# Unused products of the unit matrix on TensorE in a two-layer vision tower: 8 or 20 in each shared expert tile of the passage, 8, 14 and 10 at three later places

## The chip, the core and the metric

One core of one Trainium2 chip runs the kernel. The time is device time in microseconds of one execution, and the smaller the better. All times below are in microseconds (us) from the start of the profiled execution unless they are marked ns.

## What is computed

The reference takes 32 images of 96 x 96 x 3, cuts each into 36 patches, adds a class token (37 tokens of width 192 per image) and sends them through two layers:

```python
h = tok_ref(x, W_proj, b_proj, cls_token, pos_embedding)          # 32 x 37 x 192
h = h + L0_attn(layernorm(h))       # linear attention, 12 heads of 16
h = h + L0_ffn(layernorm(h))        # one shared expert, and 2 of 8 routed experts by token
h = h + L1_attn(layernorm(h))       # softmax attention under a strided causal mask
h = h + L1_ffn(layernorm(h))        # router, half of the tokens by expert, MLP and attention inside
```

An expert is `silu(min(x @ W1, 10)) * clip(x @ W3, -10, 10) @ W2` with a hidden width of 768. A routed token's output is the weighted sum over its two experts.

## The kernel before

The order of the work on each engine is written out by hand; there is no scheduler. Five instruction streams run side by side and meet through semaphores. Semaphores are named by what they report: `M["clip"]` for instance counts the clipped tiles.

The tokens lie in 16 tiles of 128 rows (two images each, 64 rows per image), worked in 8 pairs ("duos"). The stages, in order of time:

- Embedding and first attention: 8 pairs. While they run, SyncE loads the expert weights, ScalarE and VectorE split them into two halves of float16 (`units`, L1250 on VectorE).
- The expert layer: 10 shared tiles and 26 routed tiles of 128 rows, numbered q = 0 to 35. Tiles 0 to 6 are shared (`SHARED_FIRST` = 7), tiles 7 to 32 routed, tiles 33 to 35 shared again. The text calls the stretch of tiles q = 2 to 6 the passage: while TensorE works on them, VectorE computes the routing (places, row table `rows_at`, expert of each tile), which the routed tiles need.
- Second attention: 8 pairs, `attention_step`, with GpSimd gathering the expert rows (`got`) of a coming pair.
- Second feed-forward layer: 8 pairs, `ffn_step`.

One tile of the expert layer on TensorE is `gate_up(q)` and, one tile later, `down(q)`. `gate_up` calls `first_layer(q, at, g, m)` four times, for halves g = 0, 1 and for gate (m = 0) and up (m = 1); each is 15 products of float16, 128 columns by 128 weights. Each call waits for the turned rows (`xt_in`) and for its bank: the gate bank is free when ScalarE's `silu` of the tile before has read it, the up bank when VectorE's clip (`upc`, L1353) has. `down(q)` is 18 products and waits for VectorE's `eh` (L1361).

A routed tile's weights are chosen at run time. Ahead of the first one TensorE's sequencer waits for `routed` and `stage_free`, loads a word of expert numbers and computes the addresses (`word_of`, `bytes_of`, `addresses`). The rows of a tile come by GpSimd's indirect DMA into `xg` (L444) and by SyncE's transposing DMA (L332) into `xt16`; for tile 7 and later the indirect DMA needs `rows_at`, which VectorE copies (L1495) after TensorE's 32 short products of `rows_by_place` (L733).

Behind `down(35)` TensorE waits for the weights of the second attention (`c1_in`) and for `xn` of pair 0, turns it (L541), computes value columns (L800, L804) and queries and keys (L779, L780) of pair 0, and then the same of pair 1. In the last attention step (pair 7) the order on TensorE is: output products of pair 6, transposes of the probabilities (L836), the router's spread (L861), weighted values (L847), transposes of `ao` (L541), output products of pair 7 (L554, L555), transposes of `yn` (L541), then queries, keys and values (L779 to L791) of the first `ffn_step`, and its scores (L827).

The tile `ident` is the unit matrix, 128 x 128, float32. `banks` is PSUM, 8 banks of 512 columns; `bank(j, n)` is bank 4j + n.

Of the kernel before, what the change touches and what calls it, by code (L numbers as in the profile page):

```python
# [13 lines left out]
P = 128  # L14
# [24 lines left out]
SHARED_FIRST = 7  # L39
# [40 lines left out]
def vit(nc, x_patches, tok_w, tok_pos, tok_onehot, tok_addrows, l0_qkv, l0_proj, ident_in, hmask17,  # L80
# [10 lines left out]
    with ExitStack() as ctx:  # L91
# [3 lines left out]
        banks = ctx.enter_context(nc.psum_tensor("banks", [P, 8, 512], F32))[:, :, :]  # L95
        keep = Place(nc, -(-nc.sbuf_base // 32) * 32)
        ident = keep.take("ident", [P, P])
# [437 lines left out]
        def _(pe):  # L535
            def turned_duo(src, b, d, j, ready, done):

                pe.wait_ge(ready, d + 1)
                for c in range(2):
                    for t in range(2):  # L540
                        mm = pe.transpose(bank(j, b)[:, (2 * c + t) * P:(2 * c + t + 1) * P], src[j][:, t, c * P:(c + 1) * P], ident)  # L541
                mm.then_inc(done, 1)
# [58 lines left out]
            def gate_logits(d, j, b):  # L601
# [2 lines left out]
                    mm = rows_by_weights(banks[:, b, 8 * t:8 * t + 8], gate_cols, j, P, t, w_g, slice(0, 8))  # L604
                mm.then_inc(A0["lg_mm"], 1)

            def column_bytes(part, g, m, f):
                return LAYER1 * part + 2 * (FFN * m + P * (3 * g + f))

# [3 lines left out]
            def addresses(at, f):  # L613

                for g, m in ((f // 3, 0), (f // 3, 1)):
                    for part in range(3):
                        pe.compute_val(at + (weights_at + column_bytes(part, g, m, f % 3) + LAST_COLUMN))

            def first_layer(q, at, g, m):

                b, free, done = ((1, "silu", "gate_mm"), (3, "clip", "up_mm"))[m]
                pe.wait_ge(xt_in[q % XTS], 16 * (q // XTS) + 16)
                if q > 0:

                    pe.wait_ge(M[free], 2 * q + g - 1)
                for f in range(3):
                    o = banks[:, b + g, P * f:P * f + P]
                    c0 = P * (3 * g + f)

                    for i, (part, x) in enumerate(((0, 0), (0, 2), (1, 0), (2, 1), (2, 3))):  # L630
                        if at is None:
                            w = w13s[part][:, m, c0:c0 + P]
                        else:
                            w = weights[:, bass.ds(at + column_bytes(part, g, m, f), 2 * P)].bitcast(F16)
                        mm = pe.matmul(o, w, xt16[q % XTS][:, x, :], start=(i == 0), stop=(i == 4))  # L635
                mm.then_inc(M[done], 1)

            def gate_up(q, at=None):
                for g in range(2):
                    for m in range(2):  # L640
                        first_layer(q, at, g, m)

            def down(q, at=None, coming=None):
                pe.wait_ge(M["lo"], 2 * q + 2)
# [92 lines left out]
            for q in range(2, SHARED_FIRST):  # L737
                if q == 3:
                    places()
                gate_up(q)  # L740
                if q == SHARED_FIRST - 2:
                    rows_by_place()
                down(q - 1)
# [11 lines left out]
            behind, at = None, bytes_of(word, 0)  # L755
            for f in range(6):
                addresses(at, f)
            for r in range(ROUTED_TILES):
                q = SHARED_FIRST + r
                gate_up(q, at)  # L760
                if r % GROUP == GROUP - 1 and r + 1 < ROUTED_TILES:

                    word = word_of(r // GROUP + 1)
                coming = bytes_of(word, r + 1) if r + 1 < ROUTED_TILES else None
                down(q - 1, behind, coming)
                behind, at = at, coming
            for q in range(ROUTED_END, MTILES):
                gate_up(q)
                down(q - 1, behind)
                behind = None  # L770
            down(MTILES - 1)

            def queries_keys(a, w, f0, k1, d, j, x_set):
                pe.wait_ge(x_set, d + 1)
# [97 lines left out]
            def attention_step(d, j, more, most):  # L872
                if 3 <= d < 6:
                    beta_rows(d, j, d - 3)
                if more:
                    value_columns(A1, w_l1, 2 * QK, 65, d + 1, 1 - j, A1["xt"])
                    if d > 0:
                        pe.wait_ge(A1["at"], d)
                    queries_keys(A1, w_l1, 0, 65, d + 1, 1 - j, A1["xt"])
                    if 4 <= d < 7:  # L880
                        pe.wait_ge(bw_added, d - 3)
                    value_rows(A1, d + 1, 1 - j)
                if not more:
                    out_projection(d - 1, 1 - j)
                turned_probs(A1, d, j)
                if not more:
                    spread_probs(0, 0)
                elif d > 0:
                    out_projection(d - 1, 1 - j)
                weighted_values(A1, d, j)  # L890
                if more:
                    scores(A1, d + 1, 1 - j)
                if most:
                    if d > 0:
                        pe.wait_ge(A1["h"], d)
                    turned_duo(xn, 0, d + 2, j, A1["xn"], A1["xt_mm"])
                turned_duo(ao, 2, d, j, A1["ao"], A1["at_mm"])

            def out_projection(d, j):
# [934 lines left out]
```

## Time and profile before

| | us |
|---|---|
| three timed executions | 618.17, 621.86, 623.46 |
| their median | 621.86 |
| the profiled execution, its time | 622.21 |
| its span, first to last instruction | 620.4 |
| TensorE products busy | 554.2 (89%) |
| VectorE busy | 441.7 (71%) |
| ScalarE busy | 280.3 (45%) |
| GpSimd busy | 119.0 (19%) |
| mean granted clock of TensorE | 0.951 of full |

The span leaves 1.8 us of the execution's time outside. The page gives for each engine a line of 40 slices of 15.5 us with the busy share in tenths, and a line PEclk with the clock that TensorE was granted. A row of the timeline gives start, duration, engine, line, operation, output and inputs, their size, the number of instructions merged, and in brackets the idle time of the engine before it and what ended it. The duration of a group of products holds a drain of about 0.17 us behind the last that the next group overlaps. A float32 product appears as two records. The granted clock is 1.0 at 2.4 GHz and 0.5 at 1.2 GHz; a window that holds both shows the mean.

### The profile page before, as it was taken

How to read it: one execution, taken by the hardware profiler on the slowest of the kernel's cores; microseconds unless marked ns; L12 is line 12 of the kernel's file. 1: busy time of each engine (PE TensorE's matmuls, PEld its weight loads, DVE VectorE, ACT ScalarE, POOL GpSimd, SP SyncE). 2: the span in 40 equal slices, each digit the busy share in tenths (PEclk: the TensorE clock that was granted, in tenths of full speed). 3: DMA queues.
4: the chain of work that ended last, by engine and by line, in shares of the span. 5: the costliest groups of instructions: out<-in, count | busy, mean ns of one | idle time of the engine just before them, and what ended most of it. 6: DMA issues, size and time to landing. Idle time of an engine off the chain costs nothing.

```text
span 620.4 us, 15561 instructions
## 1 busy us (share of the span) xinstructions
PE 554.2 (89%) x6167; PEld 514.3 (83%) x6167; DVE 441.7 (71%) x1150; ACT 280.3 (45%) x575; POOL 119.0 (19%) x149
## 2 busy tenths in 40 slices
PE   5799999887758999999999689998799999999995
PEld 4788889777657999999999578687688888988895
DVE  0289989867996766676666587999657776777651
ACT  0134554537532444444444455555244555455534
POOL 2121111302005212222203524542011001100100
PEclk9799999888888999999999789999679999999998
DMA  8257677664403273533322731210000000000000
GB/s 309 94 190 209 212 232 217 185 181 121 99 17 88 72 147 94 94 73 77 86 60 55 205 107 27 45 34 2 1 1 9 1 9 8 8 1 8 8 10 7
DMA packets 52658, 52.84 MB, mean 85 GB/s; under 512 B 33979, under 2 KB 42350, under 8 KB 52334
## 3 DMA queue, kind: packets, MB, share of 16 engines
q1 hardware_dynamic: 48046, 37.71, 22.2%
q0 software_dynamic: 4544, 14.16, 8.8%
q8 instruction: 50, 0.82, 0.5%
q14 instruction: 18, 0.15, 0.1%
HBM read 40.59 MB, written 6.55 MB: 76 GB/s over the span
## 4 chain that ended last, share of the span: by engine, by line
PE 50%; DVE 27%; DMA 6%; ACT 6%; issue 4%; DVEq 4%; POOL 2%; SPq 1%; ACTq 0%; POOLq 0%
PE banks L635 15%; PE banks L657 6%; DVE weights L1250 5%; PE banks L550 4%; PE banks L541 3%; DMA xt<-xg 2%; PE banks L779 2%; PE banks L790 2%; PE banks L929 2%; PE banks L791 2%; PE banks L780 2%; PE banks L930 2%; DVE yn L1644 2%; ACT weights L989 2%; DMA got<-moe_rows_out,gather_at 2%
## 5 line engine op out<-in xcount | busy, mean ns | idle before, releaser
L635 PE MATMUL banks<-xt,weights 128*128 128x128 f16 x1560 | 92.9, 221 | 2.7 <-DMA xt<-xg 2.7
L635 PEld LDWEIGHTS banks<-xt,weights 128*128 x1560 | 90.2, 99 | 3.2 <-DMA xt<-xg 3.2
L1353 DVE TENSOR_SCALAR upc<-banks 128x384 f32<-128x384 f32 x72 | 40.0, 556 | 40.6 <-PE banks L635 40.6
L996 ACT COPY xc<-banks 128x512 f32<-128x512 f32 x48 | 28.2, 586 | 80.8 <-PE banks L541 80.8
L444 POOL DMA_INDIRECT xg<-moe_rows_in,rows_at x36 | 38.2, 1062 | 133.3 <-DMA xt<-xg 87.9
L1056 ACT CAST eh<-h 128x384 f16<-128x384 f32 x72 | 36.4, 508 | 56.5 <-DVE h L1356 56.5
L1047 ACT ACTIVATE sil<-banks 128x384 f32<-128x384 f32 x72 | 34.9, 490 | 50.9 <-PE banks L635 50.8
L499 POOL TENSOR_TENSOR rs<-ve,neghalf 128x2 f32<-128x2 f32 x24 | 18.6, 777 | 180.3 <-DVE ve L1230 180.3
L635 PE MATMUL banks<-xt,w13s 128*128 128x128 f16 x600 | 40.4, 231 | 11.3 <-DVE upc L1353 7.6
L635 PEld LDWEIGHTS banks<-xt,w13s 128*128 128x128 f16 x600 | 38.3, 104 | 12.5 <-issue 8.7
L657 PE MATMUL banks<-weights,eh 128*128 x468 | 43.5, 246 | 0.1
L550 PE MATMUL banks<-w_tok,patches 128*128 128x192 f32 x192 | 40.8, 372 | 3.2 <-DMA patches<-x_patches_dram 3.2
L1361 DVE TENSOR_TENSOR eh<-h,eh 128x384 f16<-128x384 f32 x72 | 39.8, 555 | 3.7
L1356 DVE SCALAR_TENSOR_TENSOR h<-sil,upc 128x384 f32<-128x384 f32 x72 | 40.3, 560 | 2.5
L550 PEld LDWEIGHTS banks<-w_tok,patches 128*128 128x128 f32 x192 | 36.6, 218 | 4.8 <-issue 3.5
L657 PEld LDWEIGHTS banks<-weights,eh 128*128 128x128 f16 x468 | 36.6, 98 | 3.0 <-issue 0.8
L493 POOL DMA_INDIRECT got<-moe_rows_out,gather_at x32 | 31.9, 997 | 29.0 <-DMA moe_rows_out<-ysb 20.4
L958 PE MATMUL banks<-w_f2s,hid 128*128 128x192 f32 x192 | 33.3, 330 | 0.0
L541 PE MATMUL banks<-ident,xn 128*128 128x128 f32 x128 | 21.8, 296 | 12.2 <-DVE xn L1234 10.5
L958 PEld LDWEIGHTS banks<-w_f2s,hid 128*128 128x128 f32 x192 | 31.0, 190 | 0.9
L1133 ACT ACTIVATE kx<-banks,m_k 128x296 f32<-128x296 f32 x48 | 21.8, 510 | 20.6 <-PE banks L780 20.6
L1234 DVE TENSOR_SCALAR xn<-h,mv,rs 128x192 f32<-128x192 f32 (+1 forms) x64 | 22.4, 391 | 11.5 <-POOL rs L499 9.3
(233 smaller groups left out, 1235.3 us busy)
## 6 DMA issues: line engine op xcount, KB each, us to landing
stage<-moe_dram SPq DMA_DIRECT2D x28, 384.0 KB, 3.8
patches<-x_patches_dram POOLq DMA_DIRECT2D x16, 384.0 KB, 3.6
weights<-moe_dram SPq DMA_DIRECT2D x16, 288.0 KB, 4.6
moe_rows_out<-ysb SPq DMA_DIRECT2D x36, 96.0 KB, 2.1
weights<-moe_dram SPq DMA_DIRECT2D x8, 384.0 KB, 4.4
moe_rows_in<-rows SPq DMA_DIRECT2D x16, 96.0 KB, 2.9
w_f<-ffn_w_dram SPq DMA_DIRECT2D x1, 1536.0 KB, 10.5
w_f<-ffn_w_dram SPq DMA_DIRECT2D x1, 1484.0 KB, 7.4
```

Of the source, the lines that this page charges most:

```text
L444: pool.indirect_dma_start(out=xg[b], out_offset=None, in_=xs[0:2 * P * duos, :], in_offset=bass.IndirectOffsetOnAxis(ap=rows_at[:, q:q + 1 ...
L493: pool.indirect_dma_start(out=got[:, k, 2 * d + i, :], out_offset=None, in_=ys[0:ROUTED_TILES * P, :], in_offset=bass.IndirectOffsetOnAxis ...
L541: mm = pe.transpose(bank(j, b)[:, (2 * c + t) * P:(2 * c + t + 1) * P], src[j][:, t, c * P:(c + 1) * P], ident)
L550: mm = pe.matmul(bank(j, 0)[:, t * D:(t + 1) * D], patches[t][:, c, :], w_tok[:, c, :], start=(c == 0), stop=(c == 5))
L635: mm = pe.matmul(o, w, xt16[q % XTS][:, x, :], start=(i == 0), stop=(i == 4))
L657: mm = pe.matmul(o, eh[q % 2][:, hx, f, :], w, start=(f == 0 and i == 0), stop=(f == 5 and i == 2))
L958: pe.matmul(bank(j, 3 * t)[:, 0:D], hid[j][:, c, 2 * t:2 * t + 2, :].rearrange("p i s -> p (i s)"), w_f2s[:, c, :], start=(c == 0), stop=F ...
L1047: act.activation(sil[g], banks[:, 1 + g, 0:3 * P], ACT.Silu, scale=1 / (XSCALE * WSCALE)).then_inc(M["silu"], 1)
L1056: act.copy(eh[q % 2][:, 0, 3 * g:3 * g + 3, :].rearrange("p f n -> p (f n)"), h32[g]).then_inc(M["hi"], 1)
L1353: dve.tensor_scalar(upc[g], banks[:, 3 + g, 0:3 * P], LIMIT * XSCALE * WSCALE, -LIMIT * XSCALE * WSCALE, ALU.min, ALU.max).then_inc(M["cli ...
L1356: dve.scalar_tensor_tensor(h32[g], sil[g], SILU_LIMIT, upc[g], ALU.min, ALU.mult).then_inc(M["h"], 1)
L1361: dve.tensor_tensor(eh[q % 2][:, 1, 3 * g:3 * g + 3, :].rearrange("p f n -> p (f n)"), h32[g], eh[q % 2][:, 0, 3 * g:3 * g + 3, :].rearran ...
```

## The change

A helper `spare_products(n, b)` on TensorE issues n products of `ident` by `ident` (float32, 128 columns by 128 weights) into the first 128 columns of bank b. None waits for a semaphore, none reports to one, and nobody reads what they write. They are put at these places of TensorE's order: in the passage (q = 2 to 6) behind the first `first_layer` call of each tile, 8 of them, 20 for q = 5; 8 behind the address computations ahead of the first routed tile; 14 behind `down(35)`; 10 into bank 7 in the last attention step, ahead of the transposes of `ao`. That makes 84 products. Nothing is removed, and no other engine's instructions change.

```diff
--- before.py
+++ after.py
@@ -604,6 +604,11 @@
                     mm = rows_by_weights(banks[:, b, 8 * t:8 * t + 8], gate_cols, j, P, t, w_g, slice(0, 8))
                 mm.then_inc(A0["lg_mm"], 1)
 
+            def spare_products(n, b=0):
+
+                for _ in range(n):
+                    pe.matmul(banks[:, b, 0:P], ident, ident, start=True, stop=True)
+
             def column_bytes(part, g, m, f):
                 return LAYER1 * part + 2 * (FFN * m + P * (3 * g + f))
 
@@ -635,10 +640,12 @@
                         mm = pe.matmul(o, w, xt16[q % XTS][:, x, :], start=(i == 0), stop=(i == 4))
                 mm.then_inc(M[done], 1)
 
-            def gate_up(q, at=None):
+            def gate_up(q, at=None, spare=0):
                 for g in range(2):
                     for m in range(2):
                         first_layer(q, at, g, m)
+                        if g == 0 and m == 0:
+                            spare_products(spare)
 
             def down(q, at=None, coming=None):
                 pe.wait_ge(M["lo"], 2 * q + 2)
@@ -737,7 +744,7 @@
             for q in range(2, SHARED_FIRST):
                 if q == 3:
                     places()
-                gate_up(q)
+                gate_up(q, None, 20 if q == SHARED_FIRST - 2 else 8)
                 if q == SHARED_FIRST - 2:
                     rows_by_place()
                 down(q - 1)
@@ -755,6 +762,7 @@
             behind, at = None, bytes_of(word, 0)
             for f in range(6):
                 addresses(at, f)
+            spare_products(8)
             for r in range(ROUTED_TILES):
                 q = SHARED_FIRST + r
                 gate_up(q, at)
@@ -769,6 +777,7 @@
                 down(q - 1, behind)
                 behind = None
             down(MTILES - 1)
+            spare_products(14)
 
             def queries_keys(a, w, f0, k1, d, j, x_set):
                 pe.wait_ge(x_set, d + 1)
@@ -894,6 +903,8 @@
                     if d > 0:
                         pe.wait_ge(A1["h"], d)
                     turned_duo(xn, 0, d + 2, j, A1["xn"], A1["xt_mm"])
+                if not more:
+                    spare_products(10, 7)
                 turned_duo(ao, 2, d, j, A1["ao"], A1["at_mm"])
 
             def out_projection(d, j):
```

TensorE's order around tile q = 5 of the passage, before (`w13s` are the shared expert's weights in parts, `xt` the turned rows):

```order
L635 MATMUL banks<-xt_174,w13s_97 128x128 x2
L635 MATMUL banks<-xt_174,w13s_95 128x128 [waits m_clip,xt_in2]
L635 MATMUL banks<-xt_174,w13s_95 128x128
L635 MATMUL banks<-xt_174,w13s_96 128x128
```

and now:

```order
L640 MATMUL banks<-xt_174,w13s_97 128x128 x2
L610 MATMUL banks<-ident 128x128 x20
L640 MATMUL banks<-xt_174,w13s_95 128x128 [waits m_clip,xt_in2]
L640 MATMUL banks<-xt_174,w13s_95 128x128
L640 MATMUL banks<-xt_174,w13s_96 128x128
```

The 20 products stand ahead of the instruction that waits for VectorE's clip; the wait itself stays where it was. The other tiles of the passage have 8 at the same place.

TensorE's order ahead of the first routed tile, before (`tile_experts` is the word of expert numbers, the ISA rows are the sequencer's arithmetic):

```order
L657 MATMUL banks<-w2s_99,eh_185 128x192
L749 TENSOR_LOAD tile_experts [waits routed,stage_free]
L749 ISA x2
L617 ISA x7
L635 MATMUL banks<-xt_173,weights 128x128 [waits m_silu,xt_in1]
```

and now:

```order
L664 MATMUL banks<-w2s_99,eh_185 128x192
L756 TENSOR_LOAD tile_experts [waits routed,stage_free]
L756 ISA x2
L622 ISA x7
L610 MATMUL banks<-ident 128x128 x8
L640 MATMUL banks<-xt_173,weights 128x128 [waits m_silu,xt_in1]
```

The 8 products come behind the load and the arithmetic of the sequencer, so they can't start before these are through, and ahead of the wait for the turned rows.

TensorE's order in the last attention step, before (`vx` values, `pt` turned probabilities, `ao` the attention's output, `aot` the same turned):

```order
L847 MATMUL banks<-vx_120,pt_207 64x51 [waits l1_vx,l1_pt]
L847 MATMUL banks<-vx_120,pt_207 64x51 x15
L541 MATMUL banks<-ident,ao_61 128x128 [waits l1_ao]
L541 MATMUL banks<-ident,ao_61 128x128 x3
L554 MATMUL banks<-w_l1o,aot_114 128x192 [waits l1_vx,l1_at]
```

and now:

```order
L856 MATMUL banks<-vx_120,pt_207 64x51 [waits l1_vx,l1_pt]
L856 MATMUL banks<-vx_120,pt_207 64x51 x15
L610 MATMUL banks<-ident 128x128 x10
L541 MATMUL banks<-ident,ao_61 128x128 [waits l1_ao]
L541 MATMUL banks<-ident,ao_61 128x128 x3
```

The 10 products fill the place in which TensorE waits for `ao`.

## Rows read from the trace of the kernel before

**Rows 1.** Windows: length; PE, PEld, DVE, ACT, POOL busy (instructions); PEclk; DMA share, GB/s

```profile
182.80:187.20 4.40, 4.31 (x42) 4.34 (x43) 3.60 (x10) 2.13 (x5) 0.00 (x0) 0.51 0.07 22
...
197.40:200.80 3.40, 3.23 (x31) 3.23 (x32) 0.00 (x0) 0.49 (x1) 3.01 (x2) 0.51 0.73 177
200.80:340.00 139.20, 138.63 (x2218) 135.58 (x2216) 97.04 (x184) 60.74 (x142) 29.86 (x30) 1.00 0.39 84
...
346.90:354.40 7.50, 6.25 (x31) 5.61 (x32) 3.20 (x11) 2.60 (x9) 4.04 (x5) 0.54 0.85 256
357.40:360.70 3.30, 3.30 (x36) 3.02 (x29) 3.01 (x5) 2.00 (x3) 0.00 (x0) 1.00 0.75 279
...
436.40:443.10 6.70, 6.70 (x30) 5.63 (x32) 2.81 (x11) 2.12 (x4) 0.00 (x0) 0.50 0.01 2
...
446.60:456.80 10.20, 8.85 (x32) 8.27 (x32) 6.11 (x26) 2.89 (x6) 1.61 (x2) 0.50 0.00 0
```

**Rows 2.** The chain that ended last, 190 to 198: start, us, what

```profile
190.24 0.11 DVE rows_at L1495
...
191.17 2.80 DMA xg<-moe_rows_in,rows_at
...
193.99 3.54 DMA xt<-xg
```

**Rows 3.** Timeline of TensorE, 177 to 208: start, us, instruction, [wait before it]

```profile
177.21 1.00 PE L635 MATMUL banks<-xt,w13s 128*128 128x128 f16 x15 [0.32 <-ACT sil L1047]
182.89 4.66 PE L635 MATMUL banks<-xt,w13s 128*128 128x128 f16 x45 [4.68 <-DVE upc L1353]
187.38 0.95 PE L733 MATMUL banks<-rows 128*128 128x26 f16 x32
...
197.57 5.02 PE L635 MATMUL banks<-xt,weights 128*128 128x128 f16 x60 [2.27 <-DMA xt<-xg]
...
203.91 3.51 PE L635 MATMUL banks<-xt,weights 128*128 128x128 f16 x60
```

**Rows 4.** Timeline of TensorE, 342 to 361

```profile
342.43 1.66 PE L657 MATMUL banks<-w2s,eh 128*128 128x192 f16 x18 [0.90 <-DVE eh L1361]
347.01 0.63 PE L541 MATMUL banks<-ident,xn 128*128 128x128 f32 x4 [2.93 <-DVE xn L1234]
348.78 1.35 PE L800 MATMUL banks<-xc,w_l 128*128 128x148 f32 x4 [1.13 <-ACT xc L996]
...
354.62 0.60 PE L541 MATMUL banks<-ident,xn 128*128 128x128 f32 x4
...
357.45 0.78 PE L800 MATMUL banks<-xc,w_l 128*128 128x148 f32 x4
...
360.70 0.38 PE L813 MATMUL banks<-ident,xr 128*111 128x128 f32 x2
```

**Rows 5.** Timeline of TensorE, and of VectorE's last row of `yn`, 442 to 460

```profile
442.53 1.39 PE L847 MATMUL banks<-vx,pt 111*64 111x51 f32 x32
445.98 0.66 PE L541 MATMUL banks<-ident,ao 128*128 128x128 f32 x4 [2.06 <-DVE ao L1585]
447.31 1.01 PE L554 MATMUL banks<-w_l1o,aot 128*128 128x192 f32 x2 [0.67 <-ACT aot L996]
...
448.97 0.17 DVE L1645 COPY yn<-sg 128x8 f32<-128x8 f32 x1
...
450.03 1.06 PE L541 MATMUL banks<-ident,yn 128*128 128x128 f32 x4
...
459.17 0.99 PE L827 MATMUL banks<-kx,qp 64*64 64x111 f32 x32
```

**Rows 6.** Timeline of TensorE: two products of the gate

```profile
122.66 0.37 PE L554 MATMUL banks<-w_g,kvm 128*128 128x8 f32 x2
122.88 0.37 PE L555 MATMUL banks<-w_g,kvm 128*128 128x8 f32 x2
```

**Rows 7.** The waits of TensorE: for whom, us, times, longest

```profile
PE banks L635 <- DVE upc L1353: 7.6, 4, 4.7
```

## The prediction

> **What bounds the kernel now.** I read the windows first, for the granted clock of TensorE by stretch [rows 1], then the chain of waits through the end of the passage [rows 2], the timeline of TensorE around each inserted place [rows 3 to 5], and last the rows that price one spare product [rows 6] and the sum of its waits in the passage [rows 7].
>
> In the routed loop TensorE is the bound: 138.63 of 139.20 us busy at clock 1.00 [rows 1]. What counts there is only when the loop starts and at what clock. It starts at 197.57, and the chain to that moment has no product in it: VectorE writes the row table at 190.24, GpSimd's gather starts at 191.17 and takes 2.80 until the rows are there, the transposing DMA issued at 193.99 takes 3.54, which ends at 197.53 [rows 2]. In the shared tiles before it VectorE is the bound: TensorE waits four times for the clipped tile, 7.6 us in all, 4.7 once [rows 7], and a faster product there has nobody waiting for it.
>
> What the change can reach is the clock. The page's PEclk line has dips, and the windows show 0.51 (half of full speed, the 1.2 GHz level) in 182.8 to 187.2, 0.51 in 197.4 to 200.8, 0.54 in 346.9 to 354.4, 0.50 in 436.4 to 443.1 and 0.50 in 446.6 to 456.8 [rows 1]. Before four of these five the engine had waited: 4.68 us before 182.89, 2.27 before 197.57 [rows 3], 2.93 before 347.01 [rows 4], 2.06 before 445.98 [rows 5]. These are the waits into which the spare products go. The stretch from 436.4 gets none.
>
> By the Trainium skill (TensorE: Matmul & The Clock Gate, "Why this matters for your kernels") only a longer idle gap between bursts than the last three of these brings the lower clock back. By that rule three of the five dips should not be there and filling the waits would give nothing. The trace disagrees: 0.51 stands behind a wait of 2.27 us [rows 1, 3]. I go by the trace, and keep "nothing changes" as a rival with a small chance.
>
> **The price of one spare product.** The trace has no float32 product of 128 columns by 128 weights that isn't a transpose. From below: the 128x8 products of the gate have almost nothing to stream, and each pair of records starts 0.22 us after the one before (122.66 to 122.88), which is the two passes of weight loading [rows 6]. From above: two records of the 128x148 products; value columns and keys with queries, 2 + 4 + 8 products, of which 4 are of half width, take 357.45 to 360.70 = 3.25 us, about 0.25 for each full one [rows 4]. I take 0.22 at the full clock (128 columns are nearer to the weight-bound row), and the double, 0.44, at the half clock. So 8 cost 1.8 us, 20 cost 4.4, 14 cost 3.1, 10 cost 2.2.
>
> **Part by part.**
> The passage, q = 2 to 6 (8, 8, 8, 20, 8 products). They stand behind the first 15 products of a tile and ahead of the instruction that waits for VectorE's clip. For q = 5 the first 15 start at 177.21 and take 0.84 of streaming, so the 20 run from 178.05 to 182.45, and the next product may start at 182.89 anyway [rows 3]: they fit by 0.4. The 45 products behind them, 4.66 us at the half clock, come to little more than half, and TensorE ends the tile 2 us earlier. That gives nothing: what is waited for is the row table, which needs the 32 short products (now 187.38 to 188.33) and is written at 190.24 behind VectorE's own work [rows 2, 3]. For q = 3, 4 and 6 the 24 products cost 5.3 us against the remaining 2.9 us of waits [rows 7], plus what TensorE gains by being faster ahead of q = 3 and of q = 6; q = 2 runs ahead of VectorE. An overrun of some tenths delays clip products that have 1.9 us of slack to 190.24. Sum of the passage: 0, between 0 and +0.5.
>
> 8 products ahead of the first routed tile. They stand behind 10 instructions of the sequencer (the load of the experts' word and the address computations), shown below in the order. TensorE's last product of the shared tile streams until about 195.15 (197.57 less the wait of 2.27 and a drain of some 0.15); when the sequencer is through isn't shown, only that it is by 197.57. If it is at once, the 8 end at 196.9; if it takes until 195.8 they end at 197.55, still ahead of 197.57. If it needs until 197.5 they push the loop back by 1.8. I take no delay, and +1.8 as the far end. The gain: the first routed tile takes 197.57 to 202.43 = 4.86 for its 60 products, against 3.35 (the next one: 203.91 and 3.51 with its drain of 0.17) [rows 3]. That is 1.5 us, and as the loop behind it is TensorE's at 99.6%, all of it reaches the end of the loop. SyncE's transposes and stores wait for products and move with it. Term: -1.5.
>
> 14 products behind the last shared expert tile. The last down product streams until 343.92 (342.43 + 1.5), 14 x 0.22 end at 347.0, the transpose waits for VectorE until 347.01 [rows 4]: no cost, at most +0.3 if one costs 0.24. The gain: from 348.78 to 354.62 value columns and keys of pair 0 run at the half clock, 5.84 us; the same instructions for pair 1 take 357.45 to 360.70, 3.25 us [rows 4]. The chain runs through them to ScalarE's key copies, the scores and VectorE. 5.84 - 3.25 = 2.6. What is late next: GpSimd's gathers for pair 2, whose data travel beside the last weight loads; the DMA engines are 0.75 busy until 360.7 [rows 1]. VectorE needs those rows at 361.07 now and then at 358.5. They may cap the gain, at worst at 0.4. I take 2.6 and keep this cap for the range. Term: -2.6.
>
> 10 products ahead of the last transposes of the attention, into bank 7. The products of rows 5 start at 442.53 and stream until 443.9; 10 x 0.22 end at 446.1 against 445.98: +0.1. The gain by the rows: the four output products (447.31, now 2.7 us to 450.03) take half, until 448.75; VectorE's normalised tile is only ready at 449.14 and takes the lead; transposes and the copy to 450.5; the 8 key and query products at 0.25 to 452.5; the 8 value products, of 204 columns against 148 and so at 0.35, to 455.3, where the scores start that now start at 459.17 [rows 5]. 459.2 - 455.4 = 3.8. Term: -3.7 with the overrun. If the clock is low when the 10 start they cost 4.4 and push by 2.2.
>
> **Sum.** 622.2 (the profiled execution) - 1.5 - 2.6 - 3.7 = 614.4. Two corrections. The profiled execution stands 0.35 above the median of 621.86; that makes 614.05. And the three times of before spread over 5.3 us though the work is the same, so not every execution pays all of these stretches, and after the change an execution may find others: everything behind 202 comes at another moment. I give back 1.0 of 7.8 for that and predict 615.0, 1.1% below the median. A measurement of this kernel can tell about 1% from no change, that is 6.2 us, or 615.6.
>
> **The rivals.**
> A, the falls move elsewhere. One of the last two terms fails: the clock falls at another wait (behind 348.0, or between the transposes and the copy at 446.7), or the gathers cap the second. For it: the wait of 1.13 before 348.78 stays unfilled [rows 4], and the dip at 436.4 stands where no spare product is put. 614.4 + 2.6 or + 3.7: 617 to 618. Chance 0.25.
> B, more than forecast: with the work some 4 us earlier the fall at 436.4 (6.8 us at the half clock, 6.70 of 6.70 busy [rows 1]) doesn't happen. Half of the four output products and the transposes of probabilities on the chain, about 1.9: 612.5. Chance 0.10.
> C, the clock falls in spite of the spares, or the rule of the page holds and it fell for another reason: spares at no cost, no gain, 621 to 622.5. Against it: each dip but one starts behind a wait. Chance 0.08.
> D, slower. The spares neither hold the clock nor meet it high: each takes 0.44, twice what its wait has room for. Then q = 5's 20 end at 186.9, its 45 products at 191.5, the 32 short ones at 192.4, and the row table, with it the loop, comes 2.2 late; the 8 before the loop need 3.5 from 195.2 or later, up to 1.7; the 14 end at 350.1 instead of 347.0, 3.1; the 10 push by 2.2. Together 9.2 with the gains gone: 631. The point from which it decides is the price of one against the room of its wait: 2.4 / 8 = 0.30 before the loop, 3.1 / 14 = 0.22 and 2.1 / 10 = 0.21 behind it [rows 3 to 5]; above 0.22 each costs. Against it: the loop ahead of the 14 runs at 1.00 [rows 1], so those at least start high. Chance 0.07.
>
> **How the numbers follow.** The forecast, all three kept, 613.5 to 617, has 0.50. Below 615.6 lie three quarters of it and all of B: 0.38 + 0.10 = 0.48. Above 628.1 lies most of D: 0.05. The rest, 0.47, is within 1%. The range goes from 611.5 (B and a bit) to 620.5: it holds A and the forecast and leaves out C and D.
>
> **What would show it.** In the profile after: clock 1.00 from 165 to 340 and the first routed tile at 3.5 us instead of 5.02 starting at 197.6; spares of about 0.22; no wait above 0.5 before the transposes at 347; value columns to keys of pair 0 in 3.3 us; scores of the last part 3.8 us sooner behind the last output products. A first routed product later than 197.9, or spare groups longer than 4.8 (20) and 3.4 (14), would prove a price too low; a half clock behind 347 or 446 in the new profile would make the forecast wrong by that term.

## The result, and the profile after

The changed kernel takes 614.05 us, the median of 22 executions, against 621.0 for the kernel before in as many beside it: ratio 0.9893 [0.9873, 0.9914], 1.1% faster. The forecast was 615.0. Two disturbed executions are left out of the ratios, one here (619.21) and one of the run with the 8 products alone (1089.77). The profiled execution is a favourable one: 612.14, with a span of 610.3, against 622.21 and 620.4 of the kernel before. So the two profiles stand 10.1 apart where the medians stand 7.0 apart, and a reader who adds up differences between them must know that some 3 us are the executions' own.

The page of the changed kernel, its busy times and the line of granted clock:

```profile
span 610.3 us, 15897 instructions
...
PE 560.3 (92%) x6335; PEld 520.6 (85%) x6335; DVE 441.3 (72%) x1150; ACT 280.0 (46%) x575; POOL 118.2 (19%) x149
...
PEclk9899999878999999999999999999899999999999
```

TensorE is busy for 6 us more in a span 10 us shorter. The windows of the changed kernel, over the stretches of [rows 1] and the last attention step:

```profile
core 0: us, PE busy (x) PEld busy (x) DVE busy (x) ACT busy (x) POOL busy (x), PEclk, DMA share, GB/s
178.30:187.20 8.90, 8.74 (x131) 8.58 (x130) 7.99 (x14) 2.02 (x5) 0.00 (x0) 1.00 0.04 13
195.30:200.80 5.50, 5.37 (x76) 5.19 (x77) 2.28 (x5) 1.83 (x5) 4.07 (x3) 1.00 0.76 169
200.80:338.00 137.20, 137.19 (x2196) 134.37 (x2194) 96.30 (x183) 60.09 (x141) 29.10 (x30) 1.00 0.40 85
345.00:355.00 10.00, 8.46 (x97) 7.26 (x96) 6.10 (x16) 5.32 (x14) 3.65 (x5) 1.00 0.96 293
430.00:435.00 5.00, 4.25 (x25) 3.74 (x26) 3.82 (x10) 1.72 (x5) 0.00 (x0) 0.86 0.01 3
435.00:440.00 5.00, 5.00 (x55) 4.16 (x56) 3.45 (x11) 1.02 (x2) 0.00 (x0) 0.80 0.00 0
440.00:452.00 12.00, 10.59 (x97) 9.44 (x96) 8.89 (x32) 4.40 (x9) 1.62 (x2) 1.00 0.01 1
```

All four dips that had a wait filled are at 1.00. The one at 436.4 in [rows 1], where nothing was put, is half as long: 0.86 and 0.80 over two windows of 5 us come to 3.4 us at the half clock, against 6.7 before. TensorE's timeline through the last long group of the passage and the start of the routed loop, the counterpart of [rows 3] (L610 is the spare product, L640 is L635 of before):

```profile
177.78 4.68 PE L610 MATMUL banks<-ident 128*128 128x128 f32 x40
182.62 2.67 PE L640 MATMUL banks<-xt,w13s 128*128 128x128 f16 x45 [0.15 <-DVE upc L1364]
...
195.38 2.05 PE L610 MATMUL banks<-ident 128*128 128x128 f32 x16 [0.34 <-issue]
197.48 3.52 PE L640 MATMUL banks<-xt,weights 128*128 128x128 f16 x60
```

The 20 products take 4.68 and end under the wait for the clip. The 45 products behind them take 2.67 and not 4.66, and this buys nothing, since the loop starts at 197.48 against 197.57 before. The first routed tile takes 3.52 and not 5.02. Its 8 products start at 195.38, after the sequencer's word and addresses, and end 0.05 before the tile does start. Behind the shared tiles and at pair 0 of the second attention, the counterpart of [rows 4]:

```profile
339.96 1.66 PE L664 MATMUL banks<-w2s,eh 128*128 128x192 f16 x18 [0.90 <-DVE eh L1372]
341.46 3.32 PE L610 MATMUL banks<-ident 128*128 128x128 f32 x28
344.77 0.63 PE L541 MATMUL banks<-ident,xn 128*128 128x128 f32 x4
346.26 0.77 PE L809 MATMUL banks<-xc,w_l 128*128 128x148 f32 x4 [0.86 <-ACT xc L1007]
...
350.34 0.66 PE L541 MATMUL banks<-ident,xn 128*128 128x128 f32 x4 [0.67 <-DVE xn L1245]
...
351.58 0.99 PE L836 MATMUL banks<-kx,qp 64*64 64x111 f32 x32
```

The wait of 2.93 is gone, and value columns to keys run from 346.26 to 349.5, 3.25 us. From the transposes of pair 0 to its scores it is 6.81 (344.77 to 351.58) against 9.52 before (347.01 in [rows 4] to this row):

```profile
356.53 0.99 PE L827 MATMUL banks<-kx,qp 64*64 64x111 f32 x32 [0.65 <-ACT qp L1142]
```

In the last attention step, the counterpart of [rows 5]:

```profile
436.08 1.57 PE L856 MATMUL banks<-vx,pt 111*64 111x51 f32 x32
437.57 2.50 PE L610 MATMUL banks<-ident 128*128 128x128 f32 x20
439.91 0.60 PE L541 MATMUL banks<-ident,ao 128*128 128x128 f32 x4
441.18 0.59 PE L554 MATMUL banks<-w_l1o,aot 128*128 128x192 f32 x2 [0.67 <-ACT aot L1007]
...
442.82 0.63 PE L541 MATMUL banks<-ident,yn 128*128 128x128 f32 x4
444.12 0.52 PE L788 MATMUL banks<-xc,w_f 128*128 128x148 f32 x2 [0.68 <-ACT xc L1007]
...
449.14 0.99 PE L836 MATMUL banks<-kx,qp 64*64 64x111 f32 x32
```

From the transposes of `ao` to the ffn's scores it is 9.23 (439.91 to 449.14) against 13.19. All instructions of the added line together:

```profile
L610 PE MATMUL banks<-ident x168: 275/275/377, 155.3 to 439.8; 128*128 128x128 f32 x168
its engine sat idle before it (us, times) until:
  issue: 0.9, 2
```

A record lasts 275 ns with its drain, and the next starts before that is over: 40 records take 4.68, so one product, which is two records, costs (4.68 - 0.275) / 39 x 2 = 0.226 us. Last, the chain of waits at pair 2 of the second attention, first before and then in the changed kernel (L1537 is L1548 now):

```profile
361.07 0.66 DVE h L1537 x2
```

```profile
347.88 8.63 DMA got<-moe_rows_out,gather_at
356.51 0.02 issue
356.53 0.42 DVE h L1548
```

VectorE's step for pair 2 started at 361.07 before and starts at 356.53 now, 4.5 us sooner, and it is now a gather of 8.63 us, running beside the last weight loads (DMA share 0.96 above), that releases it. That is the cap that the forecast kept for its range. TensorE's scores there are 4.95 sooner (356.53 to 351.58), so the step has lost some 0.4 on them; nothing of this is left at the router, which comes 79.1 us after the scores now and came 79.0 after them before.

The whole difference of the two profiles, in us that the changed kernel is shorter by, from landmarks on TensorE's timeline: start of the loop 0.1, first routed tile 1.5, the rest of the way to the transposes of pair 0 0.65, to its scores 2.7, to the router of the last attention step -0.05, to the transposes of `ao` 1.2, to the ffn's scores 3.95, and 0.05 behind. That is 10.1.

### The profile page after: what moved, and what is told of

It is laid out like the page before. It is cut to its first block, busy times and chain, and to the rows that moved or that the text cites. A ratio compares the mean times of both kernels' runs of the same rounds, so it can differ in the third digit from the quotient of the medians.

```text
span 610.3 us, 15897 instructions
## 1 busy us (share of the span) xinstructions
PE 560.3 (92%) x6335; PEld 520.6 (85%) x6335; DVE 441.3 (72%) x1150; ACT 280.0 (46%) x575; POOL 118.2 (19%) x149
## 4 chain that ended last, share of the span: by engine, by line
PE 50%; DVE 24%; DMA 8%; ACT 5%; issue 4%; DVEq 4%; POOL 4%; SPq 0%; POOLq 0%; ACTq 0%
PE banks L640 15%; PE banks L664 6%; DMA got<-moe_rows_out,gather_at 4%; PE banks L550 4%; DVE weights L1261 4%; PE banks L541 3%; POOL got L493 3%; PE banks L940 2%; PE banks L800 2%; PE banks L799 2%; PE banks L941 2%; DVE yn L1655 2%; ACT weights L1000 2%; PE banks L788 1%; PE banks L592 1%
## 5 line engine op out<-in xcount | busy, mean ns | idle before, releaser
L640 PE MATMUL banks<-xt,weights 128*128 128x128 f16 x1560 | 91.4, 219 | 0.1
L640 PEld LDWEIGHTS banks<-xt,weights 128*128 x1560 | 88.6, 98 | 0.5 <-DMA xt<-xg 0.4
L550 PE MATMUL banks<-w_tok,patches 128*128 128x192 f32 x192 | 38.0, 354 | 4.5 <-DMA patches<-x_patches_dram 4.5
L640 PE MATMUL banks<-xt,w13s 128*128 128x128 f16 x600 | 38.8, 226 | 2.8 <-DMA xt<-xg 1.5
L640 PEld LDWEIGHTS banks<-xt,w13s 128*128 128x128 f16 x600 | 36.6, 102 | 3.8 <-issue 2.0
L550 PEld LDWEIGHTS banks<-w_tok,patches 128*128 128x128 f32 x192 | 33.9, 205 | 6.1 <-issue 4.7
```

The costliest lines, as they stand in the source:

```text
L550: mm = pe.matmul(bank(j, 0)[:, t * D:(t + 1) * D], patches[t][:, c, :], w_tok[:, c, :], start=(c == 0), stop=(c == 5))
```

## The experiments

All times are medians. The experiments stand in four groups, each on one chip and with its own executions of the kernel before, to which its ratios are: the four parts alone (before: 621.4); no passage, transposes, twice as many and the changed kernel again (619.71); five more places, these without the passage, and half the counts (620.5); the later places only (619.45). Line numbers are those of the changed kernel, in some runs shifted by a few. One execution of each was profiled.

**The four parts, each alone.** The passage's 52 products:

```diff
-            spare_products(8)
...
-            spare_products(14)
...
-                    spare_products(10, 7)
```

> Only the 52 spare products of the passage (q = 2 to 6), none at the three later places. Theory (the passage has nobody waiting for TensorE, VectorE is the bound): the clock stands at full from about 155 to 195 in the profile and TensorE's 45 products of q = 5 take 2.7 us instead of 4.7, but the row table is written within 0.5 us of where it was and the ratio to the kernel before is 1.000, within 0.003. Rival 1 (a high clock in the passage reaches the routed loop): ratio 0.995 or lower. Rival 2 (24 products in q = 3, 4, 6 overrun their waits by 2.4 us and VectorE is held up): row table 0.5 to 2 us later, ratio 1.001 to 1.003.

Measured: 618.64, ratio 0.9964 [0.9934, 0.9993], below the 0.997 that the theory allowed. The profile doesn't put this down to the products. It is 1.4 us ahead of the kernel before already at 113.74 (same group of products at 115.17), and the first of the 52 comes some 40 us later. The row table is written 30.7 us after the reduction `place_of` (157.56 to 188.24) and was before (159.47 to 190.16).

The 8 ahead of the first routed tile (the other three taken out):

> Only the 8 spare products ahead of the first routed tile. Theory: the first routed tile's 60 products take 3.5 us in the profile against 5.0 before, and where the fall of the clock at that place is in every execution the ratio is 0.9976 (1.5 us); where it is in some only, 0.998 to 0.999. Rival (without the passage's spares the clock is low when the 8 begin or falls all the same): 60 products in 4.5 to 5.0 us, start at 198 or later, ratio 1.000 to 1.003.

Measured: 618.28, ratio 0.9949 [0.9923, 0.9974], a larger gain than either case of the theory (0.9976 at best).

The 14 behind the last shared tile:

> Only the 14 spare products behind the last shared expert tile. Theory: value columns to keys of pair 0 take 3.3 us instead of 5.8; VectorE then waits for the gathered rows of pair 2, which cap the gain at 2.0 to 2.6 us; ratio 0.996 to 0.997. Rival (the gathers cap it to almost nothing): the products are fast but VectorE's first addition of pair 2 starts within 0.5 us of where it was, relative to the end of the last expert tile; ratio 0.999 to 1.000.

Measured: 615.38, ratio 0.9903 [0.9869, 0.9937], again more than expected (0.996 to 0.997).

The 10 in the last attention step:

> Only the 10 spare products ahead of the last transposes of the attention. Theory: clock at full from there to the first scores of the last stage, which start 3.7 us sooner behind the transposes than before (13.2 us before, 9.3 in the changed kernel); ratio 0.994 to 0.996. Rival (the clock is low when they start, from the fall one attention step ahead): 10 take up to 4.4 us, the gain is 1 to 2 us, ratio 0.997 to 0.999.

Measured: 617.34, ratio 0.9919 [0.9889, 0.995], whose interval reaches into the expected 0.994 to 0.996.

All four lie below their expectations, and they multiply to 0.974, while all parts together give 0.989. So the size of a single part is not to be read from its ratio. The four share one sample of the kernel before, and each interval is 0.3% wide to either side, so noise may be a good part of it. But the profiles also show parts that overlap: in the run with the passage alone the first routed tile takes 3.52, without the 8 products in front of it, and with the 14 alone it takes 3.52 too. It is 5.02 in the kernel before and 5.15 with the 10 alone. In this order, passage, 14 and 10 alone:

```profile
195.39 3.52 PE L640 MATMUL banks<-xt,weights 128*128 128x128 f16 x60 [2.00 <-DMA xt<-xg]
...
195.98 3.52 PE L640 MATMUL banks<-xt,weights 128*128 128x128 f16 x60 [2.40 <-DMA xt<-xg]
...
197.43 5.15 PE L640 MATMUL banks<-xt,weights 128*128 128x128 f16 x60 [2.16 <-DMA xt<-xg]
```

The wait ahead of it was 2.00 with the passage alone and 2.40 with the 14 alone, both with the clock at 1.00 over that stretch, and 2.16 with the 10 alone (0.72 over 197 to 203) and 2.27 before (0.51). So the length of this one wait doesn't decide, and the 8 products can guard only against a fall that comes in some executions. With the 10 alone there was also a new dip, 0.74 over 385 to 405, in the attention loop, where no other profile has one: a fall can appear where nothing was changed.

**All but the passage.**

```diff
-                gate_up(q, None, 20 if q == SHARED_FIRST - 2 else 8)
+                gate_up(q)
```

> The change without the 52 products of the passage: 8, 14 and 10 stay. Theory (the passage's products reach nothing that is waited for): the same time as the whole change, ratio to the kernel before 0.986 to 0.992, though the profile shows the half clock somewhere between 155 and 190. Rival (a high clock in the passage carries over, since the passage alone measured 0.9964): ratio 0.992 to 0.995, 2 to 3 us above the whole change.

Measured: 611.31, ratio 0.9869 [0.9832, 0.9907]; the changed kernel in the same group took 611.84, ratio 0.9875 [0.9835, 0.9915]:

> The changed kernel once more, on the same chip as the three others of this call, to compare them with. Both theories: ratio 0.987 to 0.991. Its profile is a second sample of where the clock falls: by the theory never at the three later places, but perhaps at the waits without spare products (130 to 150, 346, 430 to 436).

The 52 products of the passage, six tenths of the added work, bring nothing that these runs can show; with intervals of 0.4% to either side, a gain or loss of 2 us would go unseen.

**Transposes in place of products.**

```diff
-                for _ in range(n):
-                    pe.matmul(banks[:, b, 0:P], ident, ident, start=True, stop=True)
+                for _ in range(2 * n):
+                    pe.transpose(banks[:, b, 0:P], ident, ident)
```

> Each spare product is replaced by two transposes of the unit matrix, of 128 columns by 128 weights and one record each, so that every place keeps its number of records and its length. Theory (what TensorE streams holds the clock, of whatever kind): the same clock and the same time as the change, ratio 0.986 to 0.992, first routed tile in 3.5 us. Rival, the rule of the Trainium skill that transposes do not count as TensorE's being busy in the same way: the clock falls as before at the three later places, first routed tile in 5.0 us where it fell before, ratio 0.998 to 1.002.

Measured: 612.22, ratio 0.9878 [0.9838, 0.9917], the same as the changed kernel beside it. The timeline row of the 28 transposes behind the last shared tile, and the window behind them:

```profile
342.60 3.22 PE L610 MATMUL banks<-ident 128*128 128x128 f32 x28
...
345.00:355.00 10.00, 8.38 (x96) 7.06 (x95) 5.91 (x18) 5.47 (x15) 4.65 (x5) 1.00 0.85 255
```

Two transposes cost what one product costs, and the clock stays at 1.00. The Trainium skill (TensorE: Matmul & The Clock Gate, "Part 4: PE-mode transpose") says that transposes don't count as busy in the same way and don't engage the clock's upper level. This run does not bear that out for float32 transposes that follow full work: the clock stayed up behind them as behind the products.

**Twice as many everywhere** (168 products).

```diff
-                for _ in range(n):
+                for _ in range(2 * n):
```

> Twice the number of spare products at every place: 16 or 40, 16, 28 and 20. It prices the products and shows what waits behind them. Theory (0.23 us each at the full clock): 40 in q = 5 end 4.5 us late, TensorE's 32 short products end at about 189.8 instead of 186 and the row table comes 0 to 0.5 late; the loop starts 1.8 later; the transposes behind the loop 3.3 later, of which 2.6 to 3.3 reach the end; 2.3 at the last place. Sum +7.5 to +8 against the change: 621 to 623, ratio 1.000 to 1.003. Rival (the waits have more room than the rows show, since clock gains elsewhere pay): ratio under 0.997.

Measured: 625.09, ratio 1.0092 [1.0057, 1.0126], 13.2 above the changed kernel in the same group. The theory had the direction right and the size too small (621 to 623). TensorE's and VectorE's rows at the tile with now 40 products:

```profile
178.35 9.15 PE L610 MATMUL banks<-ident 128*128 128x128 f32 x80
187.34 2.68 PE L640 MATMUL banks<-xt,w13s 128*128 128x128 f16 x45
189.85 0.96 PE L740 MATMUL banks<-rows 128*128 128x26 f16 x32
...
190.85 0.19 DVE L1506 CAST rows_at<-banks 128x26 int32<-128x26 f32 x1 [2.41 <-PE banks L740]
```

Now VectorE waits 2.41 us for TensorE's 32 short products before it can write the row table; in the changed kernel they are done at 186.1 (185.13 and 0.95), well ahead of 189.89. The loop starts at 204.73 against 196.42 in the changed kernel's profile of that group, so of the 60 more products ahead of it (60 x 0.226 = 13.5) 8.3 reach the loop and 5.2 are still covered. TensorE itself sets the start now: from 189.85 to 204.73 it is idle for 0.29. So the waits of the changed kernel are filled, and most of what goes beyond them is paid for: 13.2 of 84 x 0.226 = 19.0.

**Five more places** with a wait left: 11 and 12 products ahead of the transposes of `xn` in the last two steps of the embedding, 6 ahead of the first shared tile's first product, 5 ahead of `ao`'s transposes in the last attention step but one, 3 ahead of the router.

```diff
+                spare_products(6)
                 first_layer(0, None, 0, 0)
...
+                spare_products(12)
                 turned_duo(xn, 3, d, j, A0["xn"], A0["xt_mm"])
...
+                if d == DUOS - 2:
+                    pe.wait_ge(qset, d + 1)
+                    spare_products(11)
...
+                elif not most:
+                    spare_products(5, 2)
...
+            spare_products(3, 1)
             router(0, 0)
```

> The changed kernel with spare products at five more places, each filling a wait of TensorE of the changed kernel's profile at 0.225 us a product: 11 ahead of the transposes of xn in the step before last of the embedding (wait 2.51 us at 117.50), 6 ahead of the first shared tile's first product (1.47 at 132.59), 12 ahead of the transposes of xn in its last step (2.83 at 145.86), 5 ahead of the transposes of ao in the last step but one of the attention (1.13 at 428.86) and 3 ahead of the router (0.73 at 430.67). Theory (a fall of the clock answers to the wait just ahead of it): the granted clock reads 1.00 from 110 to 160 and from 425 to 452. It read 0.5 for about 10, 3.4 and 7 us after the first three waits and 3.4 us near 434, so half of 24 us, 12 us, is the most to be had; 599 to 603 us, ratio to the changed kernel 0.98. Rival A (falls come at intervals of their own and only move): the time stays at 609 to 613 and the clock reads low elsewhere. Rival B (TensorE is not what bounds the embedding there, transfers of the weights are): the clock holds, but the first routed tile starts at 194 or later, 608 to 611.

Measured: 612.63, ratio 0.9888 [0.9849, 0.9927]. The theory that I held here (599 to 603) fell. The windows of this kernel, then the first of these windows for the kernel without the passage's products, which has none of the new ones either:

```profile
110.00:130.00 20.00, 18.36 (x160) 17.10 (x158) 18.61 (x42) 8.48 (x14) 5.79 (x6) 1.00 0.92 246
130.00:160.00 30.00, 25.25 (x308) 24.12 (x308) 20.62 (x64) 20.42 (x35) 4.42 (x4) 0.94 0.35 90
160.00:200.00 40.00, 37.74 (x530) 36.25 (x531) 33.53 (x70) 12.62 (x30) 7.93 (x6) 1.00 0.33 75
```

```profile
110.00:130.00 20.00, 17.32 (x110) 16.38 (x109) 16.04 (x33) 8.63 (x15) 5.08 (x5) 0.74 0.72 215
```

The clock is held (1.00 against 0.74 in the first stretch, 0.994 as the mean of the execution; one fall is left in the second), and the time is not there. TensorE's timeline of the kernel with the five places says why:

```profile
126.62 1.13 PE L581 MATMUL banks<-v,kpos 37*128 37x136 f32 x16
127.68 1.60 PE L610 MATMUL banks<-ident 128*128 128x128 f32 x12
131.90 1.01 PE L640 MATMUL banks<-xt,w13s 128*128 128x128 f16 x15 [2.61 <-DMA xt<-xg]
```

It arrives 3.4 us sooner (126.62, in the changed kernel 129.99), spends 1.60 on spares and waits 2.61 more for the first tile's transposed rows. VectorE's reduction `place_of`, which opens the routing, starts 44.1 us after the same group of TensorE's products (L581) in the step before (113.84 to 157.97), and 43.9 in the kernel with the clock at 0.74 (114.08 to 158.01). From `place_of` to the first routed product it is 38.3 and 38.2. Neither a full clock nor a half one on TensorE moves these two stretches. VectorE and the DMAs set them: in the chain of waits from 113 to 158 VectorE's splitting of the weights (`weights`, L1269) has 21%, the transposing DMA (`xt`) 12%, and no line of TensorE more than 4%. At the clock of 0.74 three lines of TensorE have 7% each there, and it takes no longer, which suggests two paths of about the same length side by side. It was the mechanism of the expectation's rival B, though the time is above its 608 to 611.

**The same without the passage's products.**

> The same as the run before without the 52 products in the shared expert tiles of the passage. Theory: these products filled waits for VectorE at no cost and held the clock only where a fall already stood; with the embedding at full clock the time is within 1 us of the run before, 599 to 604. Rival (the passage falls are brought on by its own waits for VectorE, 2.27 us in all, and with the earlier falls gone they come back): clock under 1.00 between 155 and 200, 2 to 4 us above the run before.

Measured: 615.28, ratio 0.9926 [0.9901, 0.995], 2.7 above the run before. In its profile the clock is 0.87 over 160 to 200 and the loop starts at 200.65, 39.7 after `place_of` and 4.4 later than in the profile of the run before. Of this 1.8 was lost in the first 115 us, ahead of any spare product, 1.2 between there and `place_of`, and only 1.4 in the passage, where the two kernels differ. These 1.4 are no matter of TensorE: the row table is written 30.7 after `place_of` as elsewhere, but the gather of the first routed rows (`xg`) takes 4.77 us from its issue (192.65 to 197.42) and not 2.84. The rival named the time and the low clock, but the variant without any products up to 197 (611.31) has the passage at 0.90 and loses nothing by it. Why all 11 executions of this kernel took 614 or more stays open.

**Half the counts** (4, 7, 5, none in the passage).

```diff
-            spare_products(8)
+            spare_products(4)
...
-            spare_products(14)
+            spare_products(7)
...
-                    spare_products(10, 7)
+                    spare_products(5, 7)
```

> The changed kernel without the passage's products and with half the counts at the three later places: 4, 7 and 5 instead of 8, 14 and 10. Theory (the wait must be filled nearly whole): waits of 0.9, 1.3 and 0.9 us are left, and the falls after them come back in part: 3 to 6 us above the variant with 8, 14 and 10 (611.3), 614 to 618 us, ratio to before 0.990 to 0.997. Rival (any product in the wait is enough): 610 to 613 us, ratio 0.985 to 0.989, with clock 1.00 from 345 to 355 and from 440 to 452.

Measured: 614.09, ratio 0.988 [0.9836, 0.9923]: between the two expectations. The profile parts them by place. TensorE behind the 7 products, and the window:

```profile
343.09 1.75 PE L610 MATMUL banks<-ident 128*128 128x128 f32 x14
346.18 0.63 PE L541 MATMUL banks<-ident,xn 128*128 128x128 f32 x4 [1.34 <-DVE xn L1245]
347.95 0.96 PE L809 MATMUL banks<-xc,w_l 128*128 128x148 f32 x4 [1.14 <-ACT xc L1007]
...
345.00:355.00 10.00, 7.67 (x39) 7.01 (x40) 3.96 (x13) 4.30 (x12) 4.86 (x6) 0.67 0.84 248
```

Two waits are left, 1.34 and 1.14, and the clock falls as if nothing had been done: transposes to scores take 9.43. In the last attention step 5 products leave a wait of 0.87 and the clock is high behind it: 9.61 from `ao` to the scores. So in these profiles half is enough in one place and worth nothing in the other. The 4 ahead of the first routed tile leave a wait of 1.01, and the tile takes 3.52.

**Later places only:** the changed kernel without the passage's products, with the 5 and the 3.

> The changed kernel without the passage's products, with 5 spare products ahead of the transposes of ao in the last attention step but one and 3 ahead of the router's first product, over the waits of 1.13 and 0.73 us. Theory (a fall answers to the wait just ahead): TensorE at full clock from 426 to 452, so the turned probabilities, spread and weighted products of the last attention step take 3.4 us and not 4.2 (in the first variant with these fills it was from router to transposes of ao 8.3 us against 9.2); but the scores of the ffn gain only 0.6, as the wait for the ffn's columns grows by 0.4. Against the variant without these fills (611.3) 0.6 less: 610 to 611.5 us, ratio to before 0.985 to 0.988. Rival (the fall is given back because VectorE bounds this stretch): from router to first ffn scores 18.5 us as in the changed kernel, 611 to 613.

Measured: 611.32, ratio 0.9868 [0.9826, 0.9909]. The clock is 1.00 from 426 to 452, and router to scores take 17.9 us as against 18.5 in the changed kernel; the 0.6 is under what the medians can show (611.31 without the fills, on another chip), and the second profile of the changed kernel has 19.2 there.

## Why the prediction was right, step by step

The stretches below are differences of start times in TensorE's timeline of each profiled execution. The columns: the first routed tile; transposes of `xn` of pair 0 to its scores; router to transposes of `ao`; those to the ffn's scores; start of the routed loop to the end of the span. The run with twice as many is left out, since one record of its first routed tile is missing.

| kernel | tile | to scores | router to `ao` | `ao` to ffn | loop to end |
|---|---|---|---|---|---|
| before | 5.02 | 9.52 | 10.42 | 13.19 | 422.8 |
| passage alone | 3.52 | 9.74 | 8.27 | 13.19 | 418.9 |
| 8 alone | 3.51 | 9.64 | 9.41 | 11.94 | 418.1 |
| 14 alone | 3.52 | 7.00 | 9.58 | 13.60 | 417.6 |
| 10 alone | 5.15 | 9.37 | 8.27 | 9.61 | 420.7 |
| changed | 3.52 | 6.81 | 9.24 | 9.23 | 412.8 |
| changed, again | 3.52 | 6.99 | 9.62 | 9.61 | 414.4 |
| no passage | 3.52 | 6.87 | 9.23 | 9.23 | 411.6 |
| transposes | 3.51 | 6.96 | 9.60 | 9.62 | 413.3 |
| half | 3.52 | 9.43 | 10.70 | 9.61 | 416.4 |
| five more places | 3.52 | 6.92 | 8.27 | 9.61 | 412.4 |
| these, no passage | 3.52 | 7.77 | 8.27 | 9.62 | 412.9 |
| later places only | 3.52 | 6.90 | 8.27 | 9.61 | 411.3 |

- The price of a spare product was forecast at 0.22 and is 0.226; the ends 0.22 and 0.25 held. The groups ran at the full clock, so the double price of rival D never came, in no run.
- The passage was forecast at 0 to +0.5 and nothing else was measured: with and without it 611.84 and 611.31. The reason was right too: `place_of` to the loop takes 37.8 to 38.3 us in all profiles but two, whatever TensorE does meanwhile (39.7 with the slow gather, 47.1 with twice the products).
- The 8 products: -1.5 forecast, 1.5 in the pair of profiles. As a mean over executions it is less, since two of the four profiles with no products there (passage alone, 14 alone) have the fast tile as well; that the wait there brings a fall each time was the weak step. The products end 0.05 us before the tile, so the choice "no delay" was right, narrowly.
- The 14: -2.6 forecast. The stretch to the scores is 9.4 to 9.7 in each of the five profiles without the full 14, and 6.8 to 7.0 in seven of the eight with them in the table: 2.6 to 2.7. In the eighth (7.77) the clock is at 1.00 too, but TensorE waits 2.02 us for ScalarE's copy of `xc`, which itself comes behind a store (`moe_rows_out`) of 2.66. This is the firmest of the terms; the half count speaks for filling the whole room.
- The 10: -3.7 forecast. 11.9 to 13.6 in the four profiles without, 9.2 to 9.6 with: 13.0 less 9.5 is 3.5 as a mean. By rows the forecast had 445.98 to 455.4 for that stretch, 9.4.
- Rival B, the fall at 436.4, came in part: router to `ao` went from 10.42 to 9.24, 1.2 of its 1.9. But it is 8.27 with the passage's products alone, which stand nowhere near, so the gain is no sure effect of the change.
- Rival A's cap by the gathers is there in the chain: some 0.4 at the step for pair 2, and nothing that is left at the router.
- The 1.0 given back: the terms add up to 7.8 and the medians differ by 7.0, so 0.8. Its reason, that not every execution pays every fall, is what the table shows for the first routed tile. Its size was a guess, and that the saving came out to a tenth (6.9 forecast, 7.0 measured) is in part luck: the 8 products are worth less than their term, and the 1.2 before `ao` was not in the sum. The forecast of 615.0 also stood on a median of three executions, 621.86, where 22 gave 621.0.
- Rival C fell: all four filled places read 1.00, and the ratio's interval ends at 0.9914. The prediction's count for it is one short: before the dip at 436.4 no wait was longer than 1.12 either, so four of the five dips went against that rule and not three. Rival D fell with the price; the run with twice the products shows the other way to be slower, at the full clock: 84 products too many cost 13.2.

Open: why the four parts alone sum to more than the whole, and what costs the kernel with five places but no passage its 2.7.

## What to carry to other kernels

Idle time of TensorE can cost twice, once itself and once through the half clock behind it. In the two places where this was on the path, the second part was gone when unused work filled the wait: size it by (wait) / (price of one product), here 0.226 us, and stop short, as most of what goes beyond the room is paid for (13.2 of 19.0 us). Do it only where TensorE sets the end of the stretch behind the wait. The granted clock alone does not tell this: raising it from 0.74 to 1.00 over 20 us of a stretch that VectorE and DMAs set brought nothing.

## What the runs showed of the hardware

- The clock fell behind short waits: with 1.34 and 1.14 left it was at 0.67 over 345 to 355 (0.66 before), and with one of 0.87 left, in another place, it was at 1.00 behind it. By the Trainium skill (TensorE: Matmul & The Clock Gate, "Why this matters for your kernels") only longer gaps between bursts matter; these rows have a fall without one.
- A wait alone doesn't settle it. At the first routed tile 2.27 and 2.16 had a fall behind them, and 2.00 and 2.40 had none; 2.02 at pair 0 had none either.
- Falls are not the same in each execution. The kernel before ranged from 616.84 to 623.55 and the changed one from 609.84 to 619.21 with the same work. Part is decided early: the windows of the first 60 us have the clock at 0.94 in some profiles and 0.97 in others, and everything behind is up to 2.2 us later in the former (113.74 to 115.96 for the same group of products).
- Products of the unit matrix by itself, mostly zeros, were enough: 1.00 over 345 to 355 with 14 of them and with 28 of their float32 transposes, 0.66 over the same window before.
